# Eight weight buffers, two row buffers and an interleaved second-layer preparation in a two-layer transformer kernel

## The edit

The ring of weight buffers grows from five to eight; the three new ones lie where the attention kept other tiles, so their first loads wait for the attention's end. The ring of row buffers shrinks from three to two and moves into `xn`, and the first row loads no longer wait for the attention's end. GpSimd scatters the late rows from block 23 on (20 before), the first results are collected from block 38 as before. One list gives the order of the shared experts' pieces: their output is computed tile by tile, and a step of the second layer's preparation of the chunk before stands behind each tile. VectorE's and ScalarE's orders follow. The four load counters of `x` become two.

```diff
-RW = 5
-HS = 3
+RA, RW = 5, 8
+HS = 2
-LATE_SPREAD = 20
-FIRST_COLLECT = BLOCKS[0][1] + RW + 2
+LATE_SPREAD = 23
+FIRST_COLLECT = BLOCKS[0][1] + RW - 1
...
-            hsb = sb("hsb", [P, HS, GB, D], scope=s0)
             hTb = sb("hTb", [P, 2, CW], scope=s0)
+            wringb = sb("wringb", [P, RW - RA, WROW], scope=s0)
...
+        SHARED = [("h", 0), ("h", 1), ("h", 2)] + [("o", 0, k) for k in range(TC)] + [("h", 3), ("h", 4)]
+        for c in range(1, NC):
+            SHARED += [("s", 7, c - 2)] if c > 1 else []
+            for k in range(TC):
+                SHARED += [("o", c, k), ("s", 2 + k, c - 1)]
+            SHARED += [("s", 6, c - 1)]
+            SHARED += [("h", n) for n in (2 * c + 3, 2 * c + 4) if n < NC * SH0]
+        SHARED += [("s", 7, NC - 2)] + [("s", j, NC - 1) for j in range(2, 8)]
...
-                load(hsb[:, q % HS, 0:hi - lo, :], hs[P * lo:P * hi, :].rearrange("(b p) d -> p b d", p=P),
+                load(xn[:, q % HS, 0:hi - lo, :], hs[P * lo:P * hi, :].rearrange("(b p) d -> p b d", p=P),
                      rows_loaded[q % HS])
...
-            sp.wait_ge(attended, 1)
             for q in range(HS):
                 load_rows(q)
...
             def weights_of(b):
                 if b >= RW:
                     pool.wait_ge(y0_psum, b - RW + 1)
-                g.indirect_dma_start(wring[:, b % RW, :], None, wcat, ...
+                elif b == RA:
+                    pool.wait_ge(attended, 1)
+                g.indirect_dma_start(weights(b), None, wcat, ...
...
-            for c in range(NC):
-                if c + 1 < NC:
-                    hidden0(SH0 * (c + 1))
-                output0(c)
-                if c:
-                    layer1_start(c - 1)
-                if c + 1 < NC:
-                    hidden0(SH0 * (c + 1) + 1)
-            layer1_start(NC - 1)
+            for piece in SHARED[2:]:
+                if piece[0] == "h":
+                    hidden0(piece[1])
+                elif piece[0] == "o":
+                    output0(*piece[1:])
+                else:
+                    layer1_step(*piece[1:])
...
             for c in range(NC):
-                if c + 1 < NC:
+                if c == NC - 2:
                     combine(c + 1)
-                for j in range(5, 8):
-                    layer1_step(j, c)
+                layer1_step(5, c)
+                layer1_step(6, c)
+                if c < NC - 2:
+                    combine(c + 1)
+                layer1_step(7, c)
```

More of the change, by code:

```diff
@@ L40 @@
 GROUP_OF = {b: q for q, (lo, hi) in enumerate(GROUPS) for b in range(lo, hi)}
-RW = 5
-HS = 3
+RA, RW = 5, 8
+HS = 2
 NPLAN = 4
-LATE_SPREAD = 20
-FIRST_COLLECT = BLOCKS[0][1] + RW + 2
+LATE_SPREAD = 23
+FIRST_COLLECT = BLOCKS[0][1] + RW - 1
+assert FIRST_COLLECT + 2 * TC <= NBLK
 WROW = 2 * HID0 + KT0
@@ L361, in adaln_two_layers @@
             xall = sb("xall", [P, NT, D], scope=a0)
-            wring = sb("wring", [P, RW, WROW], scope=a0)
+            wring = sb("wring", [P, RA, WROW], scope=a0)
             zrow = sb("zrow", [P, D], scope=a0)
@@ L447, in adaln_two_layers @@
         Ls = range(2)
-        ld_x = [sem(f"ld_x{c}") for c in range(NC)]
+        ld_x, ld_xrest = sem("ld_x"), sem("ld_xrest")
         ld_c, ld_mod, ld_att0, ld_out0, ld_rel, ld_att1, ld_ffn0, ld_ffn1 = (sem(n) for n in (
@@ L553, in adaln_two_layers @@
             LATE.turned[step] = NC if LATE.turned[step] else 0
+        SHARED = [("h", 0), ("h", 1), ("h", 2)] + [("o", 0, k) for k in range(TC)] + [("h", 3), ("h", 4)]
[6 more added lines that the diff above has]
+        SHARED += [("s", 7, NC - 2)] + [("s", j, NC - 1) for j in range(2, 8)]
+        START_AT, unit = {}, 0
+        for piece in SHARED:
+            if piece[0] == "h":
+                unit = piece[1]
+            elif piece[0] == "s":
+                START_AT.setdefault(unit, []).append(piece[1:])
         def bank(b):
@@ L585, in _ @@
                 load(ccol[:, L:L + 1], t[f"L{L}_c"].rearrange("a d -> d a"), ld_c)
-            load(x[:, 0:TC, :], xin[:, 0:TC, :], ld_x[0])
+            load(x[:, 0:TC, :], xin[:, 0:TC, :], ld_x)
             for L in Ls:
@@ L593, in _ @@
             for c in range(1, NC):
-                load(x[:, TC * c:TC * (c + 1), :], xin[:, TC * c:TC * (c + 1), :], ld_x[c])
+                load(x[:, TC * c:TC * (c + 1), :], xin[:, TC * c:TC * (c + 1), :], ld_xrest)
             rel = t["L0_attn_rel_bias"]
@@ L727, in adaln_two_layers, with weights @@
         earlier, ones = silub[:, 0, :], silub[:, 1, :]
+        def weights(b):
+            i = b % RW
+            return wring[:, i, :] if i < RA else wringb[:, i - RA, :]
         def weights_turned(c):
@@ L887, in weights_of @@
                     pool.wait_ge(y0_psum, b - RW + 1)
-                g.indirect_dma_start(wring[:, b % RW, :], None, wcat, bass.IndirectOffsetOnAxis(ap=wix[:, b:b + 1], axis=0))\
+                elif b == RA:
+                    pool.wait_ge(attended, 1)
+                g.indirect_dma_start(weights(b), None, wcat, bass.IndirectOffsetOnAxis(ap=wix[:, b:b + 1], axis=0))\
                  .then_inc(w_loaded[b % RW], 16)
@@ L1058, in _ @@
                     a_.activation(hb[:, b % HB, P * k:P * (k + 1)], ps[:, b % 3, P * k:P * (k + 1)], ACT.Gelu,
-                                  bias=wring[:, b % RW, 2 * HID0 + k:2 * HID0 + k + 1]).then_inc(h_act, 1)
+                                  bias=weights(b)[:, 2 * HID0 + k:2 * HID0 + k + 1]).then_inc(h_act, 1)
             act.wait_ge(gate_d, NC)
@@ L1072, in _ @@
                                   bias=b10[:, n % SH0, k:k + 1]).then_inc(h_act, 1)
[L1073 to L1077, removed]
+                for j, c in START_AT.get(n, ()):
                     layer1_step(j, c)
@@ L1460, in turn_rows @@
                 for k in range(hi - lo):
-                    last = tr(ps[:, 5 + q % 2, P * k:P * (k + 1)], hsb[:, q % HS, k, :], ident[:])
+                    last = tr(ps[:, 5 + q % 2, P * k:P * (k + 1)], xn[:, q % HS, k, :], ident[:])
                 last.then_inc(turned_psum, 1)
@@ L1471, in hidden_block @@
                 for k in range(KT0):
-                    mm(ps[:, b % 3, P * k:P * (k + 1)], wring[:, b % RW, P * k:P * (k + 1)],
+                    mm(ps[:, b % 3, P * k:P * (k + 1)], weights(b)[:, P * k:P * (k + 1)],
                        hTb[:, q % 2, P * i:P * (i + 1)], start=True, stop=True).then_inc(h_psum, 1)
@@ L1480, in output_block @@
                     last = mm(ps[:, 3 + b % 2, 0:P], hb[:, b % HB, P * k:P * (k + 1)],
-                              wring[:, b % RW, HID0 + D * k:HID0 + D * (k + 1)], start=(k == 0), stop=(k == KT0 - 1))
+                              weights(b)[:, HID0 + D * k:HID0 + D * (k + 1)], start=(k == 0), stop=(k == KT0 - 1))
                 last.then_inc(y0_psum, 1)
@@ L1491, in hidden0, with output0 @@
                        start=True, stop=True).then_inc(h_psum, 1)
-            def output0(c):
+            def output0(c, k):
                 y = SHARED_Y + c
[L1496 to L1509, removed]
-                    layer1_step(j, c)
+                if k == 0:
+                    pe.wait_ge(h_act, SHARED_H + KT0 * SH0 * (c + 1))
+                    pe.wait_ge(y0_read, y - 1)
+                dst = ps[:, 3 + y % 2, P * k:P * (k + 1)]
+                toks = slice(P * k, P * (k + 1))
+                mm(dst, weights_turned(c)[:, toks], b20[:], start=True, stop=False)
+                for a in range(SH0 * KT0):
+                    e, q = divmod(a, KT0)
+                    last = mm(dst, hidden_units(SH0 * c + e)[:, q, toks], w20[:, e, q, :], start=False,
+                              stop=(a == SH0 * KT0 - 1))
+                if k == TC - 1:
+                    last.then_inc(y0_psum, 1)
             turn_rows(0)
@@ L2168, in _ @@
             v.tensor_scalar(dtri[:], dtri[:], 0.0, None, ALU.min).then_inc(decays, 1)
-            dve.wait_ge(ld_x[0], 16)
+            dve.wait_ge(ld_x, 16)
             ln(0, 0, 0)
@@ L2184, in _ @@
             v.tensor_copy(bst[:], ps[:, 7, 0:2 * NG].rearrange("p (a b) -> p a b", a=2)).then_inc(bst_ready, 1)
-            for c in range(1, NC):
-                dve.wait_ge(ld_x[c], 16)
+            dve.wait_ge(ld_xrest, 16 * (NC - 1))
             ln_scales(TC, NT)
```

## What the kernel has to compute

```python
def _L0_ffn_ref(x, ...):                      # 2048 x 128, all float32
    sh = gelu(einsum('td,sdh->sth', xf, sW1) + sb1)            # 2 shared experts, hidden 512
    shared = (einsum('sth,shd->std', sh, sW2) + sb2).mean(axis=0)
    topk_vals, topk_idx = top_k(xf @ rW + rb, 2)               # 2 of 8 experts a token
    w = sum(softmax(topk_vals) * onehot(topk_idx))
    h = gelu(einsum('td,edh->eth', xf, W1) + b1)
    moe = einsum('te,etd->td', w, einsum('eth,ehd->etd', h, W2) + b2)
    return shared + moe
def _L1_attn_ref(x, ...):
    q, k, v = x @ Wq, x @ Wk, x @ Wv
    latent_kv = (k + v) @ W_down_kv
    k_rec, v_rec = latent_kv @ W_up_k, latent_kv @ W_up_v      # then attention over q, k_rec, v_rec
```

## Where the time went without the edit

| | before |
|---|---|
| time, median of 3 runs | 1488.18 us |
| the profiled execution's own time | 1486.01 us |
| span of the profile | 1484.3 us |
| TensorE busy | 1293.2 us (87%) |
| ScalarE busy | 1078.9 us (73%) |
| VectorE busy | 615.0 us (41%) |
| GpSimd busy | 148.8 us (10%) |
| mean granted TensorE clock | 0.935 |

### Its profile

One profiled execution on the slowest core, in us unless ns is written; L12 is line 12 of the kernel. 1 busy time (PEld: TensorE's weight loads), 2 busy tenths in 40 slices (PEclk: granted clock), 3 DMA queues, 4 the chain that ended last, 5 costly groups with the idle time before them and its releaser, 6 DMA issues.

```text
span 1484.3 us, 21235 instructions
## 1 busy us (share of the span) xinstructions
PE 1293.2 (87%) x8454; PEld 471.9 (32%) x8459; DVE 615.0 (41%) x1533; ACT 1078.9 (73%) x1006; POOL 148.8 (10%) x163
## 2 busy tenths in 40 slices
PE   5799999999999978888876788999999999978996
PEld 4222222232222217775453222222222222223232
DVE  6545453444345334221634566243242243224236
ACT  2499989999999974443321678999989999963131
POOL 2241000000000702561400000000000000000000
PEclk9799999999999998999987799999999999988588
DMA  2123212112421326881101000000000000000000
GB/s 64 43 76 104 59 58 57 58 58 76 136 70 47 118 79 194 275 266 56 29 1 33 0 1 0 1 2 1 1 1 1 1 1 1 1 1 2 0 0 28
DMA packets 67316, 74.26 MB, mean 50 GB/s; under 512 B 12928, under 2 KB 58715, under 8 KB 67212
## 3 DMA queue, kind: packets, MB, share of 16 engines
q1 hardware_dynamic: 58540, 44.43, 9.9%
q0 software_dynamic: 8672, 28.41, 6.0%
HBM read 63.55 MB, written 13.48 MB: 52 GB/s over the span
## 4 chain that ended last, share of the span: by engine, by line
PE 58%; ACT 15%; issue 13%; DVE 13%; DMA 1%; SPq 0%; DVEq 0%; POOL 0%; ACTq 0%; POOLq 0%
PE ps L1333 19%; ACT sb_pr L1007 13%; PE ps L1313 11%; PE ps L1472 3%; PE ps L1480 3%; PE ps L1588 2%; PE ps L1504 2%; PE ps L1227 2%; PE ps L1490 2%; DVE sb_pr L1996 2%; DVE sb_yb L1732 2%; PE ps L1609 1%; DVE ps L2003 1%; PE ps L1235 1%; DVE sb_hib L1712 1%
## 5 line engine op out<-in xcount | busy, mean ns | idle before, releaser
L1007 ACT ACTIVATE sb_pr<-ps 128x1536 f32<-128x1536 f32 (+1 forms) x684 | 934.3, 1500 | 61.3 <-PE ps L1313 52.8
L1333 PE MATMUL ps<-sb_pr,sb_vh 128*9 128x512 f32 x3072 | 409.7, 606 | 1.5 <-DVE sb_pr L1996 1.3
L1313 PE MATMUL ps<-sb_qst,sb_kst 32*128 32x512 f32 (+3 forms) x1664 | 275.6, 480 | 37.3 <-ACT sb_pr L1007 27.5
L1313 PEld LDWEIGHTS ps<-sb_qst,sb_kst 32*128 32x128 f32 x1664 | 109.6, 185 | 390.8 <-ACT sb_pr L1007 348.2
L1996 DVE TENSOR_TENSOR sb_pr<-sb_pr,sb_tb 128x1024 f32<-128x1024 f32 (+7 forms) x108 | 111.1, 1063 | 78.9 <-ACT sb_pr L1007 77.6
L1333 PE MATMUL ps<-sb_pr,sb_vlo 128*9 128x512 f32 x1024 | 135.8, 603 | 2.6 <-DVE sb_pr L1996 2.4
L1313 PE MATMUL ps<-sb_qst,sb_kB 32*128 32x512 f32 (+3 forms) x576 | 103.9, 470 | 22.9 <-ACT sb_pr L1007 22.4
L2003 DVE TENSOR_TENSOR ps<-ps,sb_dtri 128x384 f32<-128x384 f32 (+2 forms) x128 | 52.1, 430 | 114.6 <-PE ps L1313 114.6
L1058 ACT ACTIVATE sb_hb<-ps,sb_wring 128x128 f32<-128x128 f32 x184 | 52.5, 369 | 59.7 <-PE ps L1472 59.7
L1313 PEld LDWEIGHTS ps<-sb_qst,sb_kB 32*128 32x128 f32 x576 | 41.2, 186 | 154.5 <-ACT sb_pr L1007 138.2
L2009 DVE COPY sb_ot<-ps 128x512 f32<-128x512 f32 x32 | 22.1, 690 | 157.1 <-PE ps L1333 157.1
(11 more groups left out here) (308 smaller groups left out, 1119.9 us busy)
## 6 DMA issues: line engine op xcount, KB each, us to landing
sb_tb<-relrows SPq DMA_DIRECT2D x32, 768.0 KB
wcat<-in_L_ffn_W_dram SPq DMA_DIRECT2D x16, 256.0 KB, 7.1
hs<-sb_zrow SPq DMA_DIRECT2D x1, 2944.0 KB, 16.0
ys<-sb_ysb SPq DMA_DIRECT2D x46, 64.0 KB
sb_hsb<-hs SPq DMA_DIRECT2D x10, 256.0 KB, 5.7
sb_x<-in_L_attn_x_dram SPq DMA_DIRECT2D x4, 256.0 KB, 5.3
sb_w<-in_L_ffn_sW_dram SPq DMA_DIRECT2D x4, 256.0 KB
out_dram<-sb_fo SPq DMA_DIRECT2D x4, 256.0 KB, 2.3
```

The lines of the kernel that those rows point to most:

```text
L1007: a_.activation(probs(L, lo, hi), ps[:, b:b + hi - lo, :], ACT.Exp).then_inc(exp_done[L], 1)
L1313: last = mm(ps[:, n % (SL * SLOTS), lo:hi], keys(v, g)[part, P * kb:P * (kb + 1)], qst[part, b % 2, v, lo:hi], start=True, stop=True)
L1333: last = mm(ps[32 * h:32 * h + VM, 6 + b % 2, :], v_[:, kb, GH * g + h, 0:VM], probs(L, GH * t + h, GH * t + h + 1)[:, 0, :], start=(kb == ...
```

## Timing with the edit

The edit cost 3.1% of the run time.

The changed kernel takes 1537.43 us (median of 4 runs, 1534.99 to 1538.71) against 1489.14 us before (4 runs): a ratio of 1.031, 95% interval 1.0268 to 1.0352, so 48 us slower. The forecast of 1519 us had the direction and the main mechanism; the time lies 1.4 us above its range.

What follows compares the result with a forecast made beforehand. The prediction took TensorE, working in program order, to set the pace where the change acts. Its terms, +60 (row waits) +3 (clock) -18 (block idle time) -3 (first rows) -10 (shared experts), summed to +32 us: 1519 us, range 1499 to 1536.

Steps and rivals of the forecast that it cites:

- Ten waits of 6 us, 60 us, all on TensorE's path: At ten group boundaries in the block stage, TensorE's turn waits 6 us for a late-issued row load: +60 us.
- The waits swallow the idle time that the blocks had, 18 us: In the block stage, the row waits absorb about 18 us of existing TensorE idle time instead of adding to it: -18.
- The first rows arrive earlier, 3 us: At the attention's end, issuing the first row load earlier removes TensorE's 3.0 us wait: -3 us.
- The gaps cost 3 us of the granted clock: After the ten boundary waits, TensorE may lose some of its granted clock: +3 us.
- The interleaving of the shared experts gains 10 us: In the shared experts, mixing second-layer steps with output tiles hides most of 13 us TensorE idle time: -10 us.
- Eight weight buffers remove the idle time of the weights: In the block stage, eight buffers instead of five should remove about 18 us of TensorE idle time, mostly weight waits.
- its rival's terms: Row waits cost 40 us, weights and shared experts gain 22 and 16: about 1487 us; chances: faster 0.07, within 0.2% 0.03.

## Review

### Why the prediction was right, and where it missed

The main cause: the change cut the row buffers from three to two and left the issue of the row loads where it was, behind the last block of a group, while TensorE turns those very rows next. TensorE then stood still ten times for 60.1 us in all, and its clock fell at each wait, so that the same 792 products of the blocks kept it busy for 113.44 us instead of 94.03, 19.4 us more. Put alone into the kernel before, the cut took the time from 1488.31 to 1553.09 us (one run); with the loads of the changed kernel issued one group sooner, and everything else of the change kept, it took 1478.37 us.

Point by point:

- *Ten waits of 6 us, 60 us, all on TensorE's path.* Right: 60.1 us in ten waits of 4.1 to 7.3 us. The size is partly luck: the parts named for one wait, 1 to 1.4 us to the issue and 5.7 us to land, add to about 7 us, and 6 was taken.
- *The waits swallow the idle time that the blocks had, 18 us.* Right: 19.5 us of it were gone. With two row buffers put into the kernel before and its five weight buffers kept, all but 1.5 us went as well, so the waits do this and the larger weight ring isn't needed for it.
- *The first rows arrive earlier, 3 us.* Right: TensorE's idle time ahead of the blocks' first turn went from 8.33 to 5.52 us, and that turn began 3.05 us sooner (558.31 against 561.36 us).
- *The gaps cost 3 us of the granted clock.* This term was put down without a row behind it; it was mis-sized and is the larger failure: the same 792 products took 113.44 us instead of 94.03, 19.4 us more. Right behind a wait the clock was 0.50, and a block's product took 1.9 us instead of 1.06. With TensorE kept busy by idle products during the waits the stage of the blocks got 18.5 us shorter at a clock of 0.99. The trace of before had shown the sign: behind the wait for the first rows four products of a turn took 1.09 us, and at a later turn without a wait 0.60; a block's product took 2.08 us there and later 1.06:

```profile
563.42 2.08 PE L1472 MATMUL ps<-sb_hTb,sb_wring 128*128 128x128 f32 x8 [0.98 <-DVE sb_hTb L2239]
...
569.50 1.06 PE L1472 MATMUL ps<-sb_hTb,sb_wring 128*128 128x128 f32 x8
```

- *The interleaving of the shared experts gains 10 us.* Its stage doesn't show that: over six profiles, three with each order, the stage was 142.4 us in the old order and 141.6 in the new one, and profiles of one order differ by up to 1.9 us. The changed kernel with the old order put back took 1546.24 us, 8.8 us more, but of the 12.3 us by which the two profiles differ, 10.8 lie outside this stage, and their cause is open. The step that failed took TensorE's idle time as something that other work fills, without following VectorE's order. VectorE now sums a chunk behind two steps of the chunk before, so that the next chunk's layer norm comes later; TensorE's idle time in the stage was 31.4 us before (141.36 - 109.96) and 30.6 after (141.20 - 110.57). The new order did take away short waits on ScalarE's results, 8.9 us before and 2.2 after, but others came in their place. The largest are of the products that sum squares for the norms, which wait until VectorE has read the ones before them (sb_nmx), and, after only, of the transposes of the normed rows (L1157); us in total, times, longest:

```profile
PE ps L1146 <- DVE sb_nmx L1705: 14.1, 3, 4.8
...
PE ps L1167 <- DVE sb_nmx L1721: 14.5, 2, 10.0
...
PE ps L1157 <- DVE sb_yb L1748: 4.6, 1, 4.6
PE ps L1157 <- issue: 3.9, 1, 3.9
```

  The first line is of before, the others of after: as much waiting in two longer waits, and 8.5 us of new ones. That VectorE's order is what moves them is read from the trace; a kernel with the new list and the old order of VectorE wasn't run.
- *Eight weight buffers remove the idle time of the weights.* With the row loads issued a group sooner the blocks gained 6.9 us of the 18 that were taken. There the waits ahead of a block's first product shrank from 15.5 to 6.0 us, and a single wait for rows took 4.9 us; the last blocks run at GpSimd's pace, one weight gather every 3.75 us, and the ring is empty there.

The two misses pull the same way: +16 us for the clock and +10 us for the shared stage. Against them stand 1.5 us more swallowed idle time and 4.3 us in two stages that the change doesn't touch. From a sum of +32 us this leads to the 52.5 us by which the profiles differ; the medians differ by 48.3. Two of the prediction's own totals are off by a little: 1488.18 + 32 is 1520 us, where it says 1519, and its rival's terms (40 us of waits, 22 and 16 us gained) give 1487 us only without the 3 us for the clock, 1490 with them.

### What to carry to other kernels

When a ring gets shorter, look for the instruction that issues its refill, not only for its size: a buffer that is free a group early is worth nothing if the load still waits for the group's end. In this kernel that one place in SyncE's order was worth 59 us (1537.43 against 1478.37), more than everything else in the change. And count a wait of TensorE by its length and by the slower work behind it: here 60.1 us of waits brought another 19.4 us of busy time for the same products.

The Trainium skill, "DMA: Bandwidth & Descriptors", section "Rules for kernel authors", has the first point as a rule: issue a transfer early, compute, and wait on its semaphore late. By it the sooner load should take the waits away, and the runs agree: 60.1 us of waits became 5.8.

### What the runs showed of the hardware that was not expected

Useless work made the kernel faster. Six idle products of 128x512 ahead of each of the ten waits for rows raised TensorE's busy time in the blocks from 113.44 to 143.56 us and shortened the stage from 173.57 to 155.06, since the clock stayed at 0.99.

The stage of the second layer's experts, with the same instructions in each kernel, took 143.30 us at a clock of 0.77 in one profile and 150.65 us at 0.72 in another. That is as much as the smaller terms of this study, so they were read from the length of their own stage and not from the total.
